# Attention scores from two float32r parts on two row tiles, with row maxima over pairs of PSUM banks

### What is the reference?

```python
def _L0_attn_ref(x, ln_w, ln_b, wq, wk, wv, wo):          # x: (4, 1024, 128)
    y = _layernorm(x, ln_w, ln_b)
    q = jnp.einsum('bsd,hde->bhse', y, wq)                 # 16 heads of 8
    k = jnp.einsum('bsd,hde->bhse', y, wk)
    v = jnp.einsum('bsd,hde->bhse', y, wv)
    scores = jnp.einsum('bhse,bhte->bhst', q, k) / math.sqrt(8)
    scores = scores + jnp.triu(jnp.full((1024, 1024), -jnp.inf), k=1)
    weights = jax.nn.softmax(scores, axis=-1)
    attn = jnp.einsum('bhst,bhte->bshe', weights, v).reshape(4, 1024, 128)
    return attn @ wo + x

x = x + _L0_attn_ref(_layernorm(x), ...)
x = x + _L0_ffn_ref(_layernorm(x), ...)                    # mixture of experts
```

### Which lines change?

- Queries and keys are split into two parts instead of three, which the kernel keeps as float32r (ScalarE writes the high part rounded to float32r, VectorE the low part from PSUM). Four products of parts take 32 partitions for a head.
- Two heads lie on partitions 0 to 33 and 64 to 97. Row matmuls use 32 partitions, column matmuls 34, where two more rows subtract the two parts of the maximum.
- The row scores of two heads go to a pair of PSUM banks, and one reduction of VectorE takes both: 20 pieces in a group instead of 48. The causal mask is added by TensorE, which writes a bf16 mask into the banks first and accumulates the diagonal blocks onto it. The partial maxima land in `cand`, and `join` reduces them.
- PSUM: two pairs of banks for rows, the turned maxima and the turned sums, three banks for columns, one for the sums.
- The maxima are turned by one transpose of 64 rows instead of eight.
- The loop over sequences is written out, and a new plan (`attention_plan`) lays the row pieces between the other matmuls.

```diff
-PARTS = 3
+PARTS = 2
+STACK = 32
+REACH = STACK + PARTS
+HALF = 64
-LEAD = 3
+LEAD = 11
+BEFORE_TURN = 3
+NC = 4
...
+def row_units():
+
+    wide = [("chunk", qt, hs) for qt in (4, 5, 6, 7) for hs in range(2)] + [("diag", qt, None) for qt in (0, 2, 4, 6)]
+    narrow = [x for hs in range(2) for x in (("segs", 1, hs), ("rest", 3, hs), ("segs", 5, hs), ("rest", 7, hs))]
...
     def load_group(sp, b, g):
+        for hp in range(2):
+            own = slice((g * 2 + hp) * 2 * HD, (g * 2 + hp + 1) * 2 * HD)
+            for a in range(PARTS):
+                at = slice(hp * HALF + a * PARTS * HD, hp * HALF + (a + 1) * PARTS * HD)
+                sp.dma_start(QS[at, g].rearrange("p s t -> p (s t)"),
+                             qd[b, :, own, :].rearrange("c (e s) t -> c e (s t)", s=2)).then_inc(s_ld[g], 16)
+                k_a = kd[b, a, own, :].rearrange("(e s) t -> e (s t)", s=2)
+                sp.dma_start(KS[at, g].rearrange("p s t -> p (s t)"),
+                             k_a.unsqueeze(0).broadcast_to([PARTS, HD, 2 * S])).then_inc(s_ld[g], 16)
...
-                def split_k(b, u):
...
-                    pool.tensor_tensor(p[:, 1], f, p[:, 0], ALU.subtract)
-                    pool.tensor_tensor(r, f, p[:, 0], ALU.subtract).then_inc(s_rest[1], 1)
-                    pool.wait_ge(s_rest[1], 2 * b + u + 1)
-                    pool.tensor_tensor(p[:, 2], r, p[:, 1], ALU.subtract).then_inc(s_parts[1], 1)
...
+                def low_parts(b, u):
+
+                    for a in range(2):
+                        whole, high, low = psum[:, 2 + 2 * u + a], parts[:, u, a, 0], parts[:, u, a, 1].bitcast(F32R)
+                        dve.wait_ge(s_part1[a], 2 * b + u + 1)
+                        if a == 0:
+                            dve.scalar_tensor_tensor(out=low, in0=whole, scalar=QSCALE, in1=high, op0=ALU.mult,
+                                                     op1=ALU.subtract).then_inc(s_parts[a], 1)
+                        else:
+                            dve.tensor_tensor(low, whole, high, ALU.subtract).then_inc(s_parts[a], 1)
...
-                        act.activation(full[:, u, a], psum[:, 2 + 2 * u + a], ACT.Copy, scale=by)
-                        act.activation(parts[:, u, a, 0], psum[:, 2 + 2 * u + a], ACT.Copy, scale=by).then_inc(s_part1[a], 1)
+                        act.activation(parts[:, u, a, 0].bitcast(F32R), psum[:, 2 + 2 * u + a], ACT.Copy,
+                                       scale=by).then_inc(s_part1[a], 1)
...
+                def row_piece(buf, j, kind, qt, hs):
+
+                    g = j % G
+
+                    def scores(hp, out, s, q, k0, n, start):
+                        at = strip(hp, STACK)
+                        return pe.matmul(out, QS[at, g, s, q * P:(q + 1) * P].bitcast(F32R),
+                                         KS[at, g, s, k0:k0 + n].bitcast(F32R), start=start, stop=True, skip_group_check=True)
+
+                    banks = [psum[:, 2 * buf + hp] for hp in range(2)]
+                    if kind == "diag":
+                        for hp in range(2):
+                            pe.matmul(banks[hp], identb[:], causal[:].rearrange("p s k -> p (s k)"), start=True, stop=False,
+                                      skip_group_check=True)
+                        for s in range(2):
+                            for q in range(2):
+                                for hp in range(2):
+                                    at = (2 * s + q) * P
+                                    last = scores(hp, banks[hp][:, at:at + P], s, qt + q, (qt + q) * P, P, False)
+                    elif kind == "segs":
+                        base = qt // 4 * HQ
+                        for q, at, n in ((qt, 0, P), (qt + 1, P, 2 * P)):
+                            for hp in range(2):
+                                last = scores(hp, banks[hp][:, at:at + n], hs, q, base, n, True)
+                    else:
+                        base, n = (0, HQ) if kind == "chunk" else (qt // 4 * HQ, 3 * P)
+                        for hp in range(2):
+                            last = scores(hp, banks[hp][:, 0:n], hs, qt, base, n, True)
+                    last.then_inc(s_rows, 1)
...
+                    for hp in range(2):
+                        c = (i * NR + r) * HG + 2 * hs + hp
+                        if c >= COLS:
+                            pe.wait_ge(s_exp, c - COLS + 1)
+                        at = strip(hp, REACH)
+                        pe.matmul(cols[c % COLS][:, 0:n], KS[at, g, hs, kt * P:(kt + 1) * P].bitcast(F32R),
+                                  QS[at, g, hs, q0:q0 + n].bitcast(F32R), start=True, stop=True).then_inc(s_cols, 1)
...
-                        dve.tensor_tensor_reduce(tile, tile, causal[:, 512 - n:], 1.0, MASKED, ALU.add, ALU.max,
-                                                 rowmax[:, w, qt, h:h + 1]).then_inc(s_max, 1)
...
+                    pair = psum[:, 2 * buf:2 * buf + 2]
+                    c = cand[:, j % 2]
+                    slot = qt % 4 // 2 * 3
+                    dve.wait_ge(s_rows, j * NU + u + 1)
+                    if kind == "diag":
+                        dve.reduce_max(c[:, :, :, qt:qt + 2, slot].rearrange("p j s t -> p (j s) t"),
+                                       pair.rearrange("p j (s t k) -> p (j s) t k", s=2, t=2), AX.X).then_inc(s_max, 1)
+                    elif kind == "segs":
+                        flat = c[:, :, hs].rearrange("p j t c -> p j (t c)")
+                        dve.reduce_max(flat[:, :, qt * NC + 3:qt * NC + 6],
+                                       pair[:, :, 0:3 * P].rearrange("p j (s k) -> p j s k", s=3), AX.X).then_inc(s_max, 1)
+                    elif kind == "rest":
+                        dve.reduce_max(c[:, :, hs, qt, 0], pair[:, :, 0:3 * P], AX.X).then_inc(s_max, 1)
                     else:
+                        dve.reduce_max(c[:, :, hs, qt, 2], pair, AX.X).then_inc(s_max, 1)
```

More of the change, by code:

```diff
@@ L42, in attention_plan @@
             rounds.append((qh, kt, q0, (qh + 1) * half - q0))
[L44 to L48, removed]
+    return rounds
+def row_units():
+    wide = [("chunk", qt, hs) for qt in (4, 5, 6, 7) for hs in range(2)] + [("diag", qt, None) for qt in (0, 2, 4, 6)]
+    narrow = [x for hs in range(2) for x in (("segs", 1, hs), ("rest", 3, hs), ("segs", 5, hs), ("rest", 7, hs))]
+    out = []
@@ L49, in attention_plan @@
     while wide or narrow:
-        order += wide[:1] + narrow[:1]
+        out += wide[:1] + narrow[:1]
         wide, narrow = wide[1:], narrow[1:]
[L52 to L85, removed]
-    return out
@@ new lines, in row_units, with attention_plan, rows @@
+    return out
+def attention_plan(rounds, groups):
+    units = row_units()
+    NR, NU = len(rounds), len(units)
+    piece = {"chunk": 1024, "diag": 1024, "segs": 768, "rest": 768}
+    def rows(j, u0, u1):
+        return [("row", j, *units[u], u) for u in range(u0, u1)] if j < groups else []
+    ring = rows(0, 0, NU) + rows(1, 0, BEFORE_TURN) + [("turn", 0)] + rows(1, BEFORE_TURN, LEAD)
+    slots = {None: range(len(ring))}
+    first_evac, second_evac = (max(k for k, r in enumerate(rounds) if r[0] == qh) for qh in range(2))
+    for i in range(groups):
+        work = rows(i + 1, LEAD, NU) + rows(i + 2, 0, BEFORE_TURN)
+        work += [("turn", i + 1)] * (i + 1 < groups) + rows(i + 2, BEFORE_TURN, LEAD)
+        weigh = [0 if x[0] == "turn" else piece[x[2]] + 150 for x in work]
+        total = sum(piece[x[0]] + 150 for x in units) + 2400
+        cost = []
+        for k in range(NR):
+            for hs in range(2):
+                cost.append(2 * rounds[(k + AHEAD) % NR][3] + 300 + (700 if hs == 0 and k in (first_evac, second_evac) else 0))
+        whole, spent, done, at = sum(cost), 0, 0, 0
+        for k in range(NR):
+            for hs in range(2):
+                begin = len(ring)
+                if i > 0 and (k, hs) == (1, 0):
+                    ring.append(("out", i - 1, 1))
+                    done += 1200
+                if (k, hs) == (first_evac + 2, 0):
+                    ring.append(("out", i, 0))
+                    done += 1200
+                spent += cost[2 * k + hs]
+                while at < len(work) and (done + weigh[at] / 2) * whole <= spent * total:
+                    ring.append(work[at])
+                    done += weigh[at]
+                    at += 1
+                if (k, hs) == (NR - 1, 1):
+                    ring += work[at:]
+                slots[i, k, hs] = range(begin, len(ring))
+    slots["end"] = range(len(ring), len(ring) + 1)
+    ring.append(("out", groups - 1, 1))
+    return units, ring, slots
@@ L459, in products @@
                         last.then_inc(s_v, 1)
-                pe.wait_ge(s_wp, 2)
+                pe.wait_ge(s_wp, 4)
                 products(0)
@@ L540, in attention, with strip @@
         L[n] for n in "E CAP ROW wo rw rb wo_s rwT rb_s s_proj s_st STORES".split())
[L541 to L546, removed]
-    HQ = 512
```

(226 more changed lines are left out.)

309 lines of the change are left out of this document (68 added, 241 removed).

### Where does the old version spend its time?

How to read it: one execution, slowest core, us unless ns; L and a number is a source line. 1 busy time by engine, 2 the same in 40 slices (tenths; PEclk the granted TensorE clock), 3 DMA queues, 4 the chain that set the end, 5 groups by cost and what they waited for, 6 DMA issues and landing times. The chain is left out here.

```text
span 822.4 us, 16432 instructions
## 1 busy us (share of the span) xinstructions
PE 686.4 (83%) x4276; PEld 319.9 (39%) x4324; DVE 541.7 (66%) x1718; ACT 460.9 (56%) x1002; POOL 224.0 (27%) x329
## 2 busy tenths in 40 slices
PE   0844397999999979999989999999987889968992
PEld 0522021333333323333333333333323766746672
DVE  3998396888888858888868888888500758210111
ACT  1454003777777747767757767767875554323440
POOL 8557000121122111121121221221222001760553
PEclk9976555999999989999999999999998859998996
DMA  6234522010110110210210101200081501443430
GB/s 112 80 140 139 174 86 83 19 55 26 65 57 27 62 63 14 71 38 36 72 45 32 67 24 55 69 5 2 3 210 45 114 1 40 141 136 124 141 108 16
DMA packets 65321, 57.47 MB, mean 70 GB/s; under 512 B 31569, under 2 KB 58962, under 8 KB 62928
## 3 DMA queue, kind: packets, MB, share of 16 engines
q1 hardware_dynamic: 54080, 48.08, 19.0%
q0 software_dynamic: 2560, 6.03, 2.0%
q10 hardware_dynamic: 8592, 2.30, 1.3%
HBM read 34.65 MB, written 21.64 MB: 68 GB/s over the span
## 5 line engine op out<-in xcount | busy, mean ns | idle before, releaser
L818 ACT ACTIVATE probs<-psum 128x512 f32<-128x512 f32 (+3 forms) x768 | 323.5, 498 | 147.7 <-PE psum L728 118.9
L707 PE MATMUL psum<-KS,QS 72*128 72x512 bf16 (+3 forms) x768 | 245.2, 350 | 45.3 <-PEq L293 20.2
L872 DVE CUSTOM_DVE_ANT_0 psum<-psum,causal 128x128 f32<-128x128 f32 (+3 forms) x512 | 246.1, 503 | 39.4 <-PE psum L707 38.2
L728 PE MATMUL psum<-QS,KS 128*128 128x512 bf16 (+3 forms) x720 | 217.8, 330 | 6.4 <-ACT probs L818 5.4
L876 DVE TENSOR_REDUCE firstmax<-psum 128x1 f32<-128x512 f32 x256 | 175.9, 687 | 52.4 <-PE psum L707 51.9
L743 PE MATMUL psum<-probs,VS 128*32 128x512 f32 (+3 forms) x1536 | 166.7, 506 | 8.3 <-issue 7.5
L685 POOL TENSOR_SCALAR_AFFINE_SELECT probs<-probs 128x512 f32<-128x512 f32 x128 | 81.4, 636 | 319.8 <-ACT probs L818 319.8
L728 PEld LDWEIGHTS psum<-QS,KS 128*128 128x128 bf16 x768 | 73.1, 97 | 190.4 <-ACT probs L818 135.9
L707 PEld LDWEIGHTS psum<-KS,QS 72*128 72x128 bf16 x768 | 74.6, 99 | 130.3 <-DVE rowmax L872 42.9
L872 DVE DVE_READ_ACCUMULATOR2_ANT rowmax<- 128x1 f32 x512 | 71.7, 140 | 0.6
L1236 POOL DMA_INDIRECT sorted_rows<-rowbuf,slot x32 | 31.5, 985 | 69.4 <-DVE slot L1427 59.9
(11 more groups left out here) (160 smaller groups left out, 613.3 us busy)
## 6 DMA issues: line engine op xcount, KB each, us to landing
QS<-q_parts SPq DMA_DIRECT2D x48, 192.0 KB
KS<-k_parts SPq DMA_DIRECT2D x48, 192.0 KB
sorted_rows<-empty SPq DMA_DIRECT2D x1, 4112.0 KB, 17.8
w_s<-in_L_ffn_w_dram SPq DMA_DIRECT2D x16, 256.0 KB, 4.6
VS<-v_columns SPq DMA_DIRECT2D x16, 236.0 KB
q_parts<-parts SPq DMA_DIRECT2D x8, 384.0 KB, 2.6
k_parts<-parts SPq DMA_DIRECT2D x8, 384.0 KB, 3.3
v_columns<-vwin SPq DMA_DIRECT2D x8, 334.0 KB, 3.7
```

Source lines behind the costliest of these rows:

```text
L707: pe.matmul(rows[buf][:, 0:w], QS[0:STACK, g, h, qt * P:(qt + 1) * P], KS[0:STACK, g, h, c * 512:c * 512 + w], start=True, stop=True).then ...
L728: pe.matmul(cols[c % COLS][:, 0:n], KS[:, g, h, kt * P:(kt + 1) * P], QS[:, g, h, q0:q0 + n], start=True, stop=True).then_inc(s_cols, 1)
L818: act.activation(probs[:, r % 4, h, 0:n], cols[(r * HG + h) % COLS][:, 0:n], ACT.Exp).then_inc(s_exp, 1)
L872: dve.tensor_tensor_reduce(tile, tile, causal[:, 512 - n:], 1.0, MASKED, ALU.add, ALU.max, rowmax[:, w, qt, h:h + 1]).then_inc(s_max, 1)
```

### What were the times without the change?

| | |
|---|---|
| median of 3 runs | 826.27 us (826.08 to 826.65) |
| profiled execution: span | 822.4 us |
| TensorE (PE) busy in it | 686.4 us, 83% |
| VectorE (DVE) busy | 541.7 us, 66% |
| ScalarE (ACT) busy | 460.9 us, 56% |
| GpSimd (POOL) busy | 224.0 us, 27% |
| exponentials, L818 | 768, 323.5 us busy |
| row scores, L707 | 768 matmuls, 245.2 us busy |
| masked maxima, L872 | 512, 246.1 us busy, and 71.7 us for reading the result |
| plain maxima, L876 | 256, 175.9 us busy |

### What was predicted before the run?

TensorE was taken to set attention's pace: 25.4 us a group, 27 with hand-overs, 4.4 less than before. That saves 66 us over 15 groups, plus some 5 ahead of the loop: 756 us, range 720 to 815.

### Faster or slower?

The edit cost 41.6% of the run time.

The kernel took 1,172.71 us (median of 4 runs, 1,161.03 to 1,178.82) against 826.17 before: 346.5 us more. The ratio is 1.4161, with an interval of 1.4076 to 1.4246; it leaves out the slow one of the four runs (1,178.82 us). The forecast was 756 us.

What follows compares the result with a forecast made beforehand.

Steps and rivals of the forecast that it cites:

- The failed step: Attention's score matmuls: bf16 price of 0.414 ns a column kept for float32r, so 9.3 us a group instead of 15.3.
- The way to a slower kernel that the prediction named: Attention scores: float32r column at 0.854 ns, pairs overlapping half, about 25 us a group, kernel some 930 us; slower 0.21.
- The term for TensorE: Attention on TensorE alone: about 25.4 us a group after the change, scores taking 6 us less.
- The allowance for hand-overs between engines: Attention: idle time at each hand-over, from few row and column buffers, lifts TensorE's 25.4 us a group to 27.
- VectorE's prices: Attention reductions: about 1,246 ns for 1,024 elements, 966 for 768; with normalisation 24 us a group, against 25.8 before.
- the forecast gain of some 5 us: Ahead of the loop: splitting leaves GpSimd and the first maxima take fewer steps, saving some 5 us.
- the 6 that the packing was to bring: Attention scores with two heads side by side: 9.3 us a group instead of 15.3, 6 less.

### Why was the prediction wrong?

The forecast was 756 us, faster by 70; the kernel took 1,172.71, slower by 346.5.

The main cause of the measured outcome is TensorE's clock. Before the change the attention ran at a granted clock of 0.98; after it at 0.50 for nearly the whole stage, with TensorE busy 96% of the time. So a value matmul, whose shape and operands the change left alone, took 1,040 ns against 613, and a score column 0.83 ns against 0.41. The score matmuls had come to stream 32 and 34 partitions for a head. With 64 partitions for each head, the rest zeros, the clock was 0.98 to 1.00 and the kernel took 900.73 us. With 34 for rows and columns, and nothing else different from the kernel with 64, two executions took 1,019 and 1,115 us (mean clock of the whole 0.732 and 0.635, against 0.881 with 64). The kernel before, cut to 32 partitions, fell from 0.98 to between 0.57 and 0.71 and took 1,009.3 us. Before, a group of four heads took 31.4 us; the ladder of the runs is:

| kernel | granted clock, 300 to 400 us | us a group | us in all |
|---|---|---|---|
| the change | 0.50 | 54.5 | 1,172.71 |
| 34 partitions for rows and columns alike | 0.50 (the longer of two) | 51.9 (the longer) | 1,114.69 and 1,019.04 |
| 64 partitions | 0.98 | 34.0 | 900.73 |
| 64 partitions, bf16 | 0.97 | 31.6 | 852.04 |
| before | 0.98 | 31.4 | 826.17 |

From 34 to 64 partitions the time falls by 214 us from the longer execution, where a group loses 17.9 of the 23.1 us that it had grown, and by 118 from the shorter. Nearly all of the loss lies in the groups: from the first exponential to the last the kernel took 838.2 us, where it had taken 494.2, and that is 344.0 of the 346.5. But the clock is not all: even at full clock, with 64 partitions, the changed kernel was slower than the one before.

- The failed step: the prediction priced every matmul after the change at the clock of before (0.414 ns a column). It was the right price for float32r at full clock: with 64 partitions 473 ns at 512 columns and 317 at 128 are 0.406 ns a column. In the change itself it was 0.83. The rows that the prediction rested on held the clock, 0.98, but it was taken as given and not as something that the change could move.
- The way to a slower kernel that the prediction named (a float32r column at 0.854 ns, pairs of heads that overlap only half) was wrong in its mechanism: float32r columns do not cost more than bf16 columns at the same clock, and pairs do overlap (the next work starts 0.24 us after a pair of 512 columns in bf16 on 64 partitions, where one alone streams for 0.212). Nor does its sum give 930 us: 25 us a group instead of 15.3, over 15 groups, is 146 us more, some 970.
- The term for TensorE, 25.4 us a group, was also too small at full clock. With 64 partitions TensorE was busy 90% of 34.0 us, 30.6; with bf16 operands besides, 84.6% of 31.6, 26.7. So 3.9 of the missing 5.2 us go with float32r. Its weight load takes 187 ns against 95, and a row pair (the row scores of two heads side by side, 512 columns) that follows a column pair starts 0.33 us behind it instead of 0.24; a column pair that follows a row pair pays almost nothing (0.24 against 0.23). In the change itself the passing between 32 and 34 partitions came on top: 0.43 us both ways, where 34 for both had 0.34 and 0.23.
- The allowance for hand-overs between engines was too small: 1.6 us a group (27 less 25.4), where TensorE stood idle for 3.4 us with 64 partitions and 4.9 with bf16 besides. Of the latter 1.1 were waits for the split maxima (13.8 us over 12.67 groups).
- Right were VectorE's prices (1,226 ns for a reduction of 1,024, forecast 1,246) and that it would not be the limit.
- Ahead of the groups the forecast gain of some 5 us was 1.5: the first exponential started at 132.6 us, before at 134.1.

What stays open: with bf16 on 32 and 34 partitions the clock moved between both levels (0.73) and the kernel took 949.14 us in its one execution. So partitions are not the only thing that bears on the clock; what stands between the matmuls, or the operand's type, has a part that these runs do not separate. Why two executions of one kernel, with 34 partitions, differ by 9% is open too. After the row matmuls end, the run with 64 partitions also fell to 0.50 (660 to 700 us), where the kernel before held 1.00 to 630; that was not tried.

The Trainium skill, "TensorE: Matmul & The Clock Gate", Part 3, advises to put small contractions into separate row tiles, which then run at once. The distances of pairs agree that they run at once (0.24 us for two heads of 512 columns); that the gain can be lost with the clock, these runs show.

### What carries over to other kernels?

Before pricing a packing of small matmuls, treat the granted clock of the stage as a term of the sum: read it before, and ask whether the change leaves the array with fewer partitions at work, since 96% busy did not keep the clock up here. If it falls, the untouched matmuls in the trace show it at once, and padding the contraction with zeros is a cheap test. Count what stands ahead of small pairs too: float32r instead of bf16 took 3.9 us of TensorE's time a group, two thirds of the 6 that the packing was to bring. And give neighbouring matmuls the same partitions: rows on 32 and columns on 34 put 0.1 to 0.2 us between pairs that 34 for both did not have.

### What was not expected of the hardware?

- Contractions padded with zeros from 32 and 34 to 64 partitions made the kernel 272 us faster (1,172.71 to 900.73), at the same count of columns.
- Two executions of one kernel on one chip differed by 9%: 1,019.04 us at a mean clock of 0.732, 1,114.69 at 0.635.
- A float32r weight load takes about 187 ns for 128 columns at full clock where a bf16 one takes 95, though its columns stream at the price of bf16 (0.406 ns against 0.414).
- Row pairs on 32 and column pairs on 34 partitions followed each other after 0.43 us in either direction; with 34 for both it was 0.34 and 0.23, with the same operands.
